# Identity products ahead of the projections, bias rows on TensorE, V placed by DMA, and a new order of work

## The diff under test

It does the following:

- After the 14 warm-up products TensorE runs nine groups of eight fp32 identity products (keep), of 128 columns each: four directly, three between the first turned tile and K, one after K and one between two turned tiles.
- b_v and b_o no longer come as rows broadcast over partitions. Both are loaded into rows 0, 32 and 64 of a tile, split into three bf16 parts (ScalarE copies, GpSimd subtracts), and added by one bf16 matmul with a tile of ones rows ahead of the V product and of each of the four output products. GpSimd's four add_bias go.
- The 12 spreading matmuls and ScalarE's five copies go; 12 DMAs on SyncE's queue place V in its chunks.
- VectorE's seven times_scale_from (five units of weights, two of h) become GpSimd's times_scale.
- V is made ahead of the queries; wv is loaded ahead of wq; the first tiles of queries are 0 and 1; the order of units, tiles and banks is new on every engine, and h ends with units 1 and 5 where it ended with 5 and 3.

```diff
+KEEP = 8
+BIAS_ROWS = 65
-SCALED_BY_DVE = {("w", 2), ("w", 5), ("w", 8), ("w", 11), ("w", 14), ("h", 1), ("h", 3)}
...
+            def load_bias():
+                sp.wait_ge(bias_zero, 1)
+                sp.dma_start(bias[0:BIAS_ROWS:32, 0:D], b_v.partition_broadcast(3)).then_inc(ld_bv, 16)
+                sp.dma_start(bias[0:BIAS_ROWS:32, D:2 * D], b_o.partition_broadcast(3)).then_inc(ld_bo, 16)
+            def place_v(n):
+                sp.wait_ge(v_copied, 1)
+                sp.wait_ge(chunk_zero, len(CHUNKS))
+                by_half = vaug.rearrange("p (n h) d -> p n h d", n=2)
+                at, w = CHUNKS[n]
+                for s, h in enumerate(CHUNK_HEADS[n]):
+                    first, end = max(at, h * CTX), min(at + w, (h + 1) * CTX)
+                    sp.dma_start(v_chunk[n][first - at:end - at, :, s, :],
+                                 by_half[first - h * CTX:end - h * CTX, :, h, :]).then_inc(v_placed, 16)
...
             def product_v():
                 pe.wait_ge(ld_ctx, 16)
                 pe.wait_ge(ld_wv, 16)
+                pe.wait_ge(bias_step, 5)
+                pe.wait_ge(ones_ready, 4)
+                nc.tensor.matmul(v_ps, ones[:, 0:CTX], bias_parts[:, 0:D], start=True, stop=False)
                 for c in range(KC):
-                    last = nc.tensor.matmul(v_ps, ctxT[:, c, :], wv[:, c, :], start=(c == 0), stop=(c == KC - 1))
+                    last = nc.tensor.matmul(v_ps, ctxT[:, c, :], wv[:, c, :], start=False, stop=(c == KC - 1))
                 last.then_inc(v_done, 1)
-            def spread_v():
-                pe.wait_ge(shift_ready, 2)
-                pe.wait_ge(v_copied, 1)
-                pe.wait_ge(k_copied, KEY_STEPS)
...
             def out_product(e):
...
+                nc.tensor.matmul(bank_of(("o", e))[:, :], ones[:, :], bias_parts[:, D:2 * D], start=True, stop=False)
...
+            def keep(n):
+                pe.wait_ge(ident_ready, IDENT_STEPS)
+                for _ in range(KEEP):
+                    nc.tensor.matmul(sc[:, 2, 512 - P:], ident[:, :], ident[:, :], start=True, stop=True)
             warm()
+            keep(0)
+            keep(1)
+            keep(2)
+            keep(3)
             turn_x(2)
-            turn_x(3)
+            keep(4)
+            keep(5)
+            keep(6)
             product_k()
+            keep(7)
             turn_largest(0)
             turn_x(0)
+            keep(8)
             turn_x(1)
             spread_largest(0)
+            product_v()
             queries(0)
+            queries(1)
+            scores(0, 1)
+            turn_x(3)
+            scores(0, 2)
+            scores(0, 0)
             queries(3)
-            scores(0, 2)
-            product_v()
-            queries(1)
-            turn_probs(0, 1, 1)
-            spread_v()
...
```

More of the change, by code:

```diff
@@ L54 @@
 CHUNK_HEADS = [range(at // CTX, (at + w - 1) // CTX + 1) for at, w in CHUNKS]
+V_PIECES = sum(map(len, CHUNK_HEADS))
 def bank_heads(bank):
@@ new lines @@
+    "exps": ((0, 1), (0, 2), (0, 0), (1, 2), (1, 1), (1, 0), (2, 2), (2, 1), (3, 2), (2, 0), (3, 1), (3, 0)),
+    "h_bound": (0, 4, 2, 3, 1, 5),
+    "h_factors": (0, 4, 2, 3, 1, 5),
+    "h_high": (0, 4, 2, 3, 1, 5),
+    "h_inverse": (0, 4, 2, 3, 1, 5),
+    "h_low": (0, 4, 2, 3, 1, 5),
+    "h_maxima": (0, 4, 2, 3, 1, 5),
+    "h_over_scale": (0, 4, 2, 3, 1, 5),
+    "h_round": (0, 4, 2, 3, 1, 5),
+    "h_rounded": (0, 4, 2, 3, 1, 5),
+    "h_squares": (0, 4, 2, 3, 1, 5),
+    "h_times_scale": (0, 4, 2, 3, 1, 5),
@@ new lines @@
+    "normalize": ((0, 0), (0, 1), (1, 0), (1, 1), (2, 0), (2, 1), (3, 1), (3, 0)),
+    "scores": ((0, 1), (0, 2), (0, 0), (1, 1), (1, 2), (1, 0), (2, 2), (2, 1), (2, 0), (3, 2), (3, 1), (3, 0)),
+    "scores_max": ((0, 1), (0, 2), (0, 0), (1, 2), (1, 1), (1, 0), (2, 2), (2, 1), (3, 2), (2, 0), (3, 1), (3, 0)),
+    "w_bound": (0, 1, 2, 3, 10, 7, 4, 5, 8, 9, 6, 16, 13, 14, 15, 11, 12),
+    "w_factors": (0, 1, 2),
+    "w_high": (0, 1, 2, 3, 5, 4, 8, 10, 7, 9, 6, 16, 15, 12, 11, 14, 13),
+    "w_inverse": (0, 1, 2, 3, 10, 4, 5, 7, 9, 8, 6, 16, 13, 14, 15, 11, 12),
@@ L332, in program @@
         bk, bq = sb("bk", [P, GROUPS]), sb("bq", [P, GROUPS])
-        bo = sb("bo", [P, D])
+        bias = sb("bias", [BIAS_ROWS, 2 * D])
+        bias_parts, ones = sb("bias_parts", [BIAS_ROWS, 2 * D], BF16), sb("ones", [BIAS_ROWS, P], BF16)
         floor = sb("floor", [P, 3])
@@ L383, in program @@
                                  for u in range(UNITS)], None)
-        y_units, _ = units("y", [x_n[:, e, :] for e in range(TILES)], y_gain)
-        h_units, _ = units("h", [flat(w_raw[:, chunk_units(n)[0]:chunk_units(n)[-1] + 1, :]) for n in range(NCH)],
+        y_units, y_amax = units("y", [x_n[:, e, :] for e in range(TILES)], y_gain)
+        h_units, h_amax = units("h", [flat(w_raw[:, chunk_units(n)[0]:chunk_units(n)[-1] + 1, :]) for n in range(NCH)],
                            (h_scales6[:, 0:1], h_scales6[:, 1:2]))
@@ L562, in _ @@
             load_x(1)
+            load_bias()
             load_u(1)
-            load_ctx()
             load_x(0)
             load_wk()
+            load_ctx()
+            load_u(3)
             load_u(2)
-            load_u(3)
-            load_bo()
+            load_wv()
             load_wq()
-            load_bv()
+            load_u(10)
+            load_u(7)
             load_u(4)
[L573 to L576, removed]
             load_u(5)
             load_u(6)
-            load_u(7)
+            load_u(8)
+            place_v(3)
+            load_u(9)
+            place_v(2)
+            place_v(4)
+            place_v(1)
+            w_turn(1)
+            place_v(0)
+            w_turn(2)
             w_turn(0)
+            w_turn(3)
             load_wo()
-            w_turn(1)
-            w_turn(3)
-            w_turn(2)
+            w_turn(5)
             w_turn(8)
+            load_u(16)
+            w_turn(10)
             w_turn(4)
             load_u(13)
-            w_turn(5)
             y_turn(0)
-            load_u(16)
-            w_turn(10)
             load_u(14)
@@ L630, in identity, with ones_rows @@
                 nc.gpsimd.memset(mhalf[:, :], -0.5).then_inc(ident_ready, 1)
+            def ones_rows():
+                nc.gpsimd.memset(bias[:, :], 0.0).then_inc(bias_zero, 1)
+                nc.gpsimd.memset(ones[:, :], 0.0).then_inc(ones_ready, 1)
+                for n, row in enumerate(range(0, BIAS_ROWS, 32)):
+                    pool.wait_ge(ones_ready, n + 1)
+                    nc.gpsimd.memset(ones[row:row + 1, :], 1.0).then_inc(ones_ready, 1)
+                pool.wait_ge(ones_ready, 4)
             def constants():
@@ L644, in x_root, with bias_rest, bias_last @@
                 nc.gpsimd.tensor_tensor(rstd[:, pair], var[:, pair], mhalf[:, pair], ALU.pow).then_inc(ln_pow, 1)
-            def add_bias(e):
-                pool.wait_ge(ld_bo, 16)
-                pool.wait_ge(xn_ready, nth("x_layernorm", e))
-                nc.gpsimd.tensor_tensor(x_res[:, e, :], x_res[:, e, :], bo[:, :], ALU.add).then_inc(xb_ready, 1)
+            def bias_rest():
+                pool.wait_ge(bias_step, 1)
+                nc.gpsimd.tensor_tensor(bias[0:33, :], bias[0:33, :], bias_parts[0:33, :], ALU.subtract) \
+                    .then_inc(bias_step, 1)
+            def bias_last():
+                pool.wait_ge(bias_step, 3)
+                nc.gpsimd.tensor_tensor(bias[0:1, :], bias[0:1, :], bias_parts[0:1, :], ALU.subtract).then_inc(bias_step, 1)
             def y_root(e):
@@ L744, in _ @@
             w_over_scale(12)
-            y_low(3)
             w_times_scale(16)
             w_times_scale(13)
+            w_times_scale(15)
+            y_low(3)
+            w_times_scale(12)
+            w_low(15)
             w_low(16)
-            w_times_scale(15)
-            w_low(13)
-            w_times_scale(12)
-            w_low(14)
-            h_over_scale(0)
-            w_low(15)
-            w_low(12)
-            h_over_scale(4)
-            w_low(11)
-            h_times_scale(0)
-            h_over_scale(1)
+            w_times_scale(11)
+            w_low(12)
+            w_times_scale(14)
+            h_over_scale(0)
+            w_low(11)
+            h_over_scale(4)
+            w_low(14)
+            h_times_scale(0)
+            w_low(13)
+            h_over_scale(2)
             h_low(0)
             h_times_scale(4)
-            h_over_scale(2)
+            h_times_scale(2)
             h_low(4)
+            h_over_scale(3)
+            h_low(2)
+            h_over_scale(1)
+            h_times_scale(3)
+            h_low(3)
+            h_times_scale(1)
             h_low(1)
-            h_times_scale(2)
             h_over_scale(5)
-            h_over_scale(3)
             h_times_scale(5)
-            h_low(2)
-            h_low(3)
             h_low(5)
@@ L946, in _ @@
+            scores(1, 1)
             turn_probs(0, 1, 1)
-            spread_v()
```

(289 more changed lines are left out.)

580 lines of the change are left out of this document (177 added, 403 removed), and 46 rows, old and new, of tables (FILL_ORDER, HALF_ORDER, SILU_ORDER, SQUARE_ORDER).

## The computation

```python
# x: (2, 2048, 512), ctx_1024: (2, 77, 512), 16 heads of 32
def xattn(q, k, v):
    qh = split_heads(q @ w_q.T + b_q)
    kh = split_heads(k @ w_k.T + b_k)
    vh = split_heads(v @ w_v.T + b_v)
    attn = softmax(einsum('bhsd,bhtd->bhst', qh, kh) / sqrt(32))
    return merge_heads(einsum('bhst,bhtd->bhsd', attn, vh)) @ w_o.T + b_o

def fp4_quant_dequant(x):          # blocks of 16 along the last axis
    scale = maximum(max(abs(xb)) / 6, 1e-12)
    q = GRID[searchsorted(MID, abs(xb / scale))] * sign(xb) * scale
    return q

def fp4_linear(x, w):
    return einsum('bsk,nk->bsn', fp4_quant_dequant(x), fp4_quant_dequant(w))

def ffn(x):                        # w_gate, w_up: (1408, 512), w_down: (512, 1408)
    return fp4_linear(silu(fp4_linear(x, w_gate)) * fp4_linear(x, w_up), w_down)

x = x + xattn(layernorm(x), ctx_1024, ctx_1024)
x = x + ffn(layernorm(x))
```

## Baseline

| what | value |
|---|---|
| median of three runs | 195.84 us (195.49 to 196.21) |
| profiled execution, slowest core's time and span | 196.33 us, 194.3 us |
| TensorE matmul busy | 173.1 us (89%) |
| GpSimd busy | 141.6 us (73%) |
| VectorE busy | 146.6 us (75%) |
| ScalarE busy | 120.6 us (62%) |
| 14 fp32 identity products at the start (28 records) | 5.30 us, from 1.68 us |
| TensorE's wait for the first normalized tile | 6.51 us, to 13.49 us |
| first turn of weight halves issued by SyncE | at 40.01 us |
| fp16 matmul of 512 columns (line 906), mean | 381 ns |

### Profiler output for the unedited kernel

The page is one execution under the profiler, slowest core; times in us unless marked ns, Lnnn a source line. Parts: engine busy times, 40 slices in busy tenths (PEclk is TensorE's granted clock), DMA queues, the critical chain, the costliest instruction groups (busy, mean ns, idle before and its releaser), DMA issues.

```text
span 194.3 us, 2811 instructions; the slowest of 8 cores (188.7 to 194.3 us)
## 1 busy us (share of the span) xinstructions
PE 173.1 (89%) x873; PEld 107.0 (55%) x873; DVE 146.6 (75%) x230; ACT 120.6 (62%) x280; POOL 141.6 (73%) x98
## 2 busy tenths in 40 slices
PE   6427999999989999898985999999999999999890
PEld 6327999589857665683342444445444554443340
DVE  0488899978897999799995798757988998460022
ACT  0464534795799999896686565765777767620000
POOL 6054466999769997969894496999999998946000
PEclk9955559888999999999997898999899899999999
DMA  4899999879925098143979396044762399446605
GB/s 157 261 272 245 242 250 348 325 179 243 144 54 108 0 147 170 41 80 64 155 180 198 76 296 115 3 56 87 147 127 54 71 165 186 84 85 55 133 0 218
DMA packets 54582, 28.28 MB, mean 146 GB/s; under 512 B 50779, under 2 KB 50907, under 8 KB 54056
## 3 DMA queue, kind: packets, MB, share of 16 engines
q1 hardware_dynamic: 54280, 28.11, 66.7%
q10 hardware_dynamic: 288, 0.00, 0.1%
HBM read 14.48 MB, written 1.05 MB: 80 GB/s over the span
## 4 chain that ended last, share of the span: by engine, by line
PE 47%; DMA 19%; POOL 13%; DVE 8%; issue 5%; ACT 4%; SPq 1%; DVEq 0%; ACTq 0%; POOLq 0%
PE tp L906 23%; DMA gu<-half 9%; PE tp L826 9%; DMA dnT<-in_wkT 7%; POOL half L481 6%; POOL w_raw L266 4%; PE sc L815 4%; DMA w_raw<-in_ffn_w 3%; POOL w_raw L289 3%; PE sc L921 2%; PE sc L834 2%; PE tp L893 2%; DVE w_raw L277 2%; PE tp L787 2%; PE sc L847 2%
## 5 line engine op out<-in xcount | busy, mean ns | idle before, releaser
L906 PE MATMUL tp<-gu,xT 128*128 128x512 f16 (+1 forms) x288 | 62.5, 381 | 3.1 <-DMA gu<-half 3.1
L481 POOL TENSOR_TENSOR half<-w_raw,half 128x1024 f16<-128x1024 f32 (+1 forms) x23 | 47.0, 2051 | 6.5 <-ACT half L477 6.5
L906 PEld LDWEIGHTS tp<-gu,xT 128*128 128x128 f16 x288 | 29.0, 102 | 36.0 <-issue 11.7
L266 POOL TENSOR_TENSOR w_raw<-w_raw,w_rec 128x1024 f32<-128x1024 f32 (+1 forms) x17 | 31.9, 1882 | 10.5 <-DVE w_rec L261 10.4
L277 DVE SCALAR_TENSOR_TENSOR w_raw<-sq,w_raw 128x1024 f32<-128x1024 f32 (+1 forms) x23 | 26.9, 1169 | 5.5 <-ACT sq L272 5.5
L477 ACT ACTIVATE half<-w_raw 128x1024 f16<-128x1024 f32 (+1 forms) x23 | 24.0, 1049 | 8.8 <-DVE w_raw L295 3.9
L272 ACT ACTIVATE sq<-w_raw 128x1024 f32<-128x1024 f32 (+1 forms) x23 | 23.3, 1014 | 8.1 <-DVE w_raw L295 2.9
L236 DVE TENSOR_REDUCE w_amax<-w_raw 128x64 f32<-128x1024 f32 (+1 forms) x17 | 20.0, 1182 | 8.3 <-DMA w_raw<-in_ffn_w 8.3
L289 POOL TENSOR_TENSOR w_raw<-w_raw,w_amax 128x1024 f32<-128x1024 f32 (+1 forms) x12 | 22.3, 1864 | 3.2 <-ACT w_amax L1159 2.4
L921 PE MATMUL sc<-dnT,gu 128*128 128x512 f16 x99 | 22.7, 379 | 0.8 <-DMA gu<-half 0.8
L283 DVE SCALAR_TENSOR_TENSOR w_raw<-sq,w_raw 128x1024 f32<-128x1024 f32 (+1 forms) x16 | 18.4, 1152 | 0.2
(11 more groups left out here) (109 smaller groups left out, 270.2 us busy)
## 6 DMA issues: line engine op xcount, KB each, us to landing
w_raw<-in_ffn_w SPq DMA_DIRECT2D x16, 512.0 KB, 13.5
x_res<-in_x SPq DMA_DIRECT2D x2, 512.0 KB, 8.3
dnT<-in_wkT SPq DMA_DIRECT2D x1, 1024.0 KB, 13.1
gu<-in_wqT SPq DMA_DIRECT2D x1, 1024.0 KB, 18.4
dnT<-in_wvT SPq DMA_DIRECT2D x1, 1024.0 KB, 24.8
wo<-in_woT SPq DMA_DIRECT2D x1, 1024.0 KB, 6.7
out<-x_res SPq DMA_DIRECT2D x4, 256.0 KB, 2.2
gu<-half SPq DMA_TRANSPOSE x17, 4.5
```

Source lines behind the costliest of these rows:

```text
L266: nc.gpsimd.tensor_tensor(blocks(u.values[n]), blocks(u.values[n]), per_block(u.rec[n]), ALU.mult) \
L481: engine.tensor_tensor(halves_of(kind, n, 1), whole_of(kind, n), halves_of(kind, n, 0), ALU.subtract) \
L906: last = nc.tensor.matmul(bank_of(name)[:, 0:width], yT[:, a, c, t * P:(t + 1) * P], gu[:, units_[0]:units_[-1] + 1, :, w, c * P:(c + 1) * P],
```

## Expected

The prediction took TensorE to bound the kernel nearly everywhere after 16 us; 195.8 us less about 3 us in front and about 1 us in the tail gave 192.0 us, with a range of 187.0 to 197.5 us.

## Measured

New time over old: 1.0096, so slower.

| | median | lowest to highest |
|---|---|---|
| kernel before, 4 executions | 195.93 us | 195.49 to 196.21 |
| changed kernel, 4 executions beside them | 197.67 us | 197.31 to 197.98 |

The ratio of the changed kernel to the one before is 1.0096, with a 95% interval of 1.0066 to 1.0126: 0.7% to 1.3% slower. The profiled execution took 197.46 us. The spans of its cores run from 190.8 to 195.7 us with a mean of 193.05; before they ran from 188.7 to 194.3 with a mean of 191.55.

The account below looks back on a forecast made before the run.

Parts of the forecast that it names:

- the front: Everything ahead of the gate products: net gain of about 3 us, after 1.9 us for five added bias-row matmuls.
- the removed spreading: In front, at V: the spread's 3.03 us go altogether.
- the price of the identity products: Ahead of the queries: about 19 us of work, about 9 filling a wait; K ends near 26 us; no net gain.
- TensorE bounds the kernel nearly everywhere after 16 us: Whole kernel: TensorE busy 173.1 of 194.3 us, so what leaves its list in front should move the end.
- The strongest way to slower: Identity products delay K, V and first scores 4 to 5 us, GpSimd delays the tail: 199 us; chance of slower 0.19.
- Its second half: Tail: GpSimd's extra 8.5 us delay the h units, as part of the way to 199 us.
- a gain of 1 us: Tail: the last long wait, for the h units, gets a half-width unit as its last, worth about 1 us.
- The stage behind: Gate and up products: bounded by TensorE, GpSimd's other products fall there; no change in time was entered.
- GpSimd's extra work: Seven products, 13.6 us, less four additions, 5.1 us; nearly even ahead of the gate products, the others in a TensorE-bound stage.

## Review

### Why the prediction was wrong

**The outcome and its cause.** The change was forecast at 192.0 us and took 197.67, 1% more than before. The main cause is that the front, where nearly all of the gain was expected, gave none: the 72 identity products are 16.8 us of TensorE's work, which fill only about half of that in waits, and what is left uses up the 3.0 us of the removed spreading matmuls, so that the first gate product starts at 93.5 us on the mean core, before and after. Put alone into the kernel before, the identity products made it 1.5% slower (194.86 against 192.39 us). The stage of the gate and up products, taken as unchanged, then took 2.0 us longer. On top, the new order puts a tiny VectorE instruction under a gapless run of GpSimd, which stalls some cores; that had one core of eight in the profiled execution of the first measurement, and seven of eight on another chip, where the changed kernel was 4% slower, not 1%.

**The step that failed: the price of the identity products.** The forecast was 19 us of work, 9 of them in a wait, K (the keys of the context) at about 3.5 us instead of 7.1, and from this no net gain and no net loss ahead of the queries; the removed spreading was then counted as won. K did take 3.53 us, and it ended at 23.46 us, as before and not near 26. But on the mean core the products took 16.1 us ahead of the first gate product and filled 7.7 us of waits, K and the turned tiles became 5.4 us shorter, and some 3 us were left as a cost. That is the term set at nothing: alone it measured 2.5 us (194.86 against 192.39), and it is as large as the spreading's 3.0 us. V became 0.8 us shorter, but since it now stands ahead of a stretch at 0.81 of the clock, not because of the identity products.

**"TensorE bounds the kernel nearly everywhere after 16 us": too broad.** Between 52 and 92 us TensorE, VectorE and ScalarE were each busy for 36.3 to 36.9 of 40 us, and after the change GpSimd for 38.4. What delays VectorE there delays all: one wait of 6.7 us brought the first gate product 9 us later. The strongest way to slower said that the identity products push K, V and the first scores back by 4 to 5 us. The first scores did come 4.9 us later, but 3.4 of that is V moved ahead of them, and K was not pushed back, so the number was met by luck. Its second half, GpSimd delaying the tail, did not happen: the stretch after the first down product became 0.5 us shorter, where a gain of 1 us had been forecast.

**The stage behind was taken as fixed.** It grew from 63.8 to 65.8 us. TensorE waited there for 0.7 us longer on the mean core, by new waits for a bank that VectorE frees and for a turned y tile; with that turn put ahead of two loads, its wait went and others came, and no time was gained. The granted clock was lower too, 0.92 for 0.94, which is 1.5 us more of lost clock. That the two add up to the loss is read from the traces; no run takes them away. On other chips, where the clock was not at 0.81, the changed kernel without its stall waited for 5.4 us in this stage and the kernel before with the identity products for 3.1 us, and the stage took 64.6 against 62.2 us. So the new order wins time ahead of this stage and loses most of it here. The clock at 0.81 was seen in stretches in both kernels. The Trainium skill, in "TensorE: Matmul & The Clock Gate", section "Seeing it yourself", tells of a limiter that takes a whole die to 13/16 of its clock under dense matmuls on three of its cores. The level agrees with the 0.81 here; the rest does not: in one execution of the changed kernel cores 0 and 1 were held at a mean of 0.854 while cores 2 and 3 of the same die had 0.995 and 0.986, and where the identity products were put alone into the kernel before, no core of eight was at 0.81 at any time. Whether the work added in front brings the lower clock later was therefore not shown.

**A stall that no row of the kernel before showed.** VectorE's y_nmean, which multiplies the negated mean of a y tile with its root, has 128x1 elements and two tensors read from SBUF. It took 0.15 us before, as GpSimd happened to sit idle around it. In the new order it is released just as GpSimd starts three low halves and a product back to back, and took 0.44, 2.65 or 6.7 us, ending with one of GpSimd's instructions. The cores of one execution, in that order: first gate product at 91.6, 96.7 and about 101 us; span 189.1, 191.5 and 195.5 to 198.4 us. Behind the longest waits TensorE's clock stood at 0.50 for 13.6 us. With the same value computed by a tensor_scalar, which took 0.20 us on all cores, the kernel took 195.36 us in its one execution that was not held at 0.81, against 198.61 and 200.71 us for the changed kernel on the same chip. The Trainium skill's page "SBUF — State Buffer", section "SBUF: two separate sides", says that VectorE with two SBUF inputs and GpSimd share a port pair that one of them holds for a whole instruction while the other waits. The trace agrees, also in that VectorE's 128x1024 additions, which read one operand from PSUM, took 1.15 to 1.23 us whether GpSimd ran beside them or not. It shows more: the wait can run over several of GpSimd's instructions.

**GpSimd's extra work: right for the stages, wrong as a whole.** It was forecast at 8.5 us, seven products less four additions, and called nearly harmless. It measured 14.2 us (155.8 against 141.6), since the forecast had left out the two subtractions that split the bias rows, 2.1 us each, and the clearing of new tiles. With the seven products given back to VectorE the kernel was no faster: 198.58 us, with the first gate product at 93.5 to 94.6 us. But in that run the stall was gone on every core (0.44 us), so the fuller GpSimd has a part in it.

**What stays open.** With the stall gone the kernel was still 2.2 us above the one before (195.36 against 193.2, on one execution). The identity products cost 2.9 us on the mean core when put alone into the kernel before (191.0 against 188.1) and 0.8 us when taken out of the new order (190.4 against 189.6); why the two differ was not taken apart. How much the stall added in the first measurement is not known either: there only one core of the profiled execution shows it, and it was not the slowest. Nor is it known why the changed kernel and its variants were held at 0.81 to the end so much more often than the kernel before, in 20 of 24 executions against 2 of 14 on two of the chips; in those executions they took 208 to 217 us.

### What to carry to other kernels

Filler matmuls are free only while TensorE would wait anyway. Count what they delay after the wait ends, and compare it with what the half clock really costs (here 3.5 us on K). A tiny VectorE instruction with two SBUF tensors on the critical chain should not sit beside a gapless run of GpSimd. A per-partition scalar operand took it out of the contention here, at 128x1 elements; it is no general cure, as a tensor_scalar on 128x2 elements waited for GpSimd in the same kernels, for up to 1.95 us. Read the spans of all cores: the slowest sets the time, and a stall that depends on a few tenths of a microsecond of phase strikes one core here and seven there.

### What the runs showed of the hardware

- A VectorE instruction of 0.15 us waited for up to 6.7 us for GpSimd, through four of its instructions in a row, and was let in at the first, second or last boundary depending on the core.
- A tensor_scalar on 128x2 elements in SBUF, 0.17 us with GpSimd idle, took 1.60 to 1.61 us on all cores of the changed kernel near 17 us, and another 1.90 us on its slowest core, where it stands in the chain that ended last:

```profile
56.69 1.90 DVE L1470 TENSOR_SCALAR wmax_all<-wmax_all 128x2 int32<-128x2 int32 x1
```

- TensorE's clock fell from 1.00 to 0.50 after waits of 2.93, 1.46 and 0.78 us between 76 and 84 us; it came back at 94 us, and the matmuls in between ran at half speed (20 records of the product of probabilities and values took 4.37 us where they had taken 2.35).
- The changed kernel had a mean core span of 193.2 us on one chip and of 192.9 us on two others (cores not held at 0.81), but the kernel before had 191.55 on the first and 188.0 on the others: a change's worth depends on the chip it is measured on.
